# Row maxima of the first attention: a kept minimum with an SBUF mask instead of a mask product and a maximum

### Which function is being tuned?

```python
q, k, v = (split_heads(x @ W + b) for W, b in ((Wq, bq), (Wk, bk), (Wv, bv)))
att = jnp.einsum('bhtd,bhsd->bhts', q, k) * (1.0 / math.sqrt(Dh))
att = jnp.where(jnp.tril(jnp.ones((T, T), dtype=bool)), att, -jnp.inf)
att = jax.nn.softmax(att, axis=-1)            # needs the maximum of each row
o = jnp.einsum('bhts,bhsd->bhtd', att, v)
```

### What does the change do?

The product with the identity goes, and so do the copies on ScalarE that made its operands. The mask becomes an SBUF tile of 512 columns, 0 but for the last 128, which hold the causal triangle. VectorE's maximum becomes one `tensor_tensor_reduce`: it adds the mask to the scores, multiplies by -1, writes the result back over the scores in PSUM, and keeps the minimum in the column of `nmx`.

```diff
-        identr = sb("identr", [P, P], F32R)
-        cmask = sb("cmask", [P, 3 * P], F32R)
+        cmask = sb("cmask", [P, T])
...
-            g_.memset(tri, 0.0).then_inc(const_p, 1)
+            g_.memset(cmask[:], 0.0).then_inc(const_p, 1)
...
-            g_.affine_select(out=tri[:, P:2 * P], in_=tri[:, P:2 * P], compare_op=ALU.is_ge, fill=MASKED, base=0,
+            g_.affine_select(out=cmask[:, T - P:], in_=cmask[:, T - P:], compare_op=ALU.is_ge, fill=MASKED, base=0,
...
-            a.activation(identr[:], ident[:], ACT.Copy).then_inc(const_a, 1)
-            act.wait_ge(const_g, 1)
-            a.activation(cmask[:], tri, ACT.Copy).then_inc(const_a, 1)
...
             def maxima(b, r):                                   # VectorE
+                if b == 0 and r == 0:
+                    dve.wait_ge(const_g, 1)
...
-                    v.tensor_reduce(out=nmx[:, g % 2, column:column + 1], in_=ps[:, MXB[count % 2], 0:(qt + 1) * P],
-                                    axis=AX.X, op=ALU.max, negate=True).then_inc(max_ready, 1)
+                    scores = ps[:, MXB[count % 2], 0:(qt + 1) * P]
+                    v.tensor_tensor_reduce(out=scores, in0=scores, in1=cmask[:, (NT - 1 - qt) * P:], scale=-1.0, scalar=-MASKED,
+                                           op0=ALU.add, op1=ALU.min, accum_out=nmx[:, g % 2, column:column + 1]).then_inc(max_ready, 1)
...
             def maxima(b, r):                                   # TensorE
-                if b == 0 and r == 0:
-                    pe.wait_ge(const_a, 2)
...
-                    mm(bank[:, 0:columns], q4[:, head, qt * P:(qt + 1) * P], k4[:, head, 0:columns], start=True, stop=False)
-                    mm(bank[:, columns - 2 * P:columns], identr[:], cmask[:, 0:2 * P] if qt else cmask[:, P:3 * P],
-                       start=False, stop=True).then_inc(mx_ps, 1)
+                    mm(bank[:, 0:columns], q4[:, head, qt * P:(qt + 1) * P], k4[:, head, 0:columns], start=True, stop=True).then_inc(mx_ps, 1)
```

More of the change, by code:

```diff
@@ L213, in first_layers @@
         ones = x3[:, DK, 0:P]
-        tri = gw[:, 0, 0:3 * P]
         ps = ctx.enter_context(nc.psum_tensor("psA", [P, 8, BANK], F32))
@@ L224, in first_layers @@
         const_g = sem("const_g")
-        const_a = sem("const_a")
         const_p = sem("const_p")
```

### Where does the old version spend its time?

One profiled execution on the slowest core, in us unless ns is written; L12 is line 12 of the kernel. 1 busy time (PEld: TensorE's weight loads), 2 busy tenths in 40 slices (PEclk: granted clock), 3 DMA queues, 4 the chain that ended last, 5 costly groups with the idle time before them and its releaser, 6 DMA issues.

```text
span 3135.6 us, 47123 instructions
## 1 busy us (share of the span) xinstructions
PE 2941.9 (94%) x14690; PEld 2279.0 (73%) x14690; DVE 2444.6 (78%) x6473; ACT 1556.6 (50%) x3726; POOL 1477.1 (47%) x2111
## 2 busy tenths in 40 slices
PE   7989999999776799999999999999999999999996
PEld 4566666666443588888888888888888888888775
DVE  4566687677553598888888888888888888888886
ACT  2457666766654244444444444444444444444454
POOL 1223444444433155455555555455555555555555
PEclk8999999999987799999999999999999999999998
DMA  3222212221110311110101010110111010101111
GB/s 123 84 70 69 94 56 66 96 69 47 36 68 24 131 39 43 58 41 28 71 28 41 27 71 28 41 58 31 38 58 41 28 71 28 41 28 71 34 41 61
DMA packets 62281, 170.70 MB, mean 54 GB/s; under 512 B 12496, under 2 KB 26064, under 8 KB 51408
## 3 DMA queue, kind: packets, MB, share of 16 engines
q1 hardware_dynamic: 62032, 167.69, 15.3%
HBM read 131.73 MB, written 35.39 MB: 53 GB/s over the span
## 4 chain that ended last, share of the span: by engine, by line
PE 61%; DVE 4%; issue 1%; ACT 1%; POOL 1%; ACTq 0%; POOLq 0%; DVEq 0%
PE psB L1743 52%; PE psB L1826 6%; PE psB L1816 3%; DVE vacc L1606 1%; DVE pTB L1655 1%; DVE room L1606 0%; DVE vacc L1602 0%; DVE nmaxB L1649 0%; DVE statsC L1712 0%; DVE rounds L1645 0%; POOL total L1443 0%; DVE room L1602 0%; ACT pTB L1525 0%; ACT late L1556 0%; DVE late L77 0%
## 5 line engine op out<-in xcount | busy, mean ns | idle before, releaser
L1743 PE MATMUL psB<-whl,rounds 128*128 128x512 f32 x6144 | 1446.7, 391 | 6.2 <-DVE vacc L1606 3.9
L1743 PEld LDWEIGHTS psB<-whl,rounds 128*128 128x128 f32 x6144 | 1148.4, 188 | 247.8 <-DVE vacc L1606 6.7
L1506 ACT ACTIVATE room<-psB,go 128x256 f32<-128x256 f32 x1024 | 422.0, 471 | 351.3 <-PE psB L1743 347.5
L1443 POOL TENSOR_TENSOR total<-room 128x256 f32<-128x256 f32 x256 | 189.3, 739 | 782.7 <-ACT room L1506 773.0
L1606 DVE SCALAR_TENSOR_TENSOR vacc<-psB,gs,vacc 128x128 f32<-128x128 f32 x1536 | 434.9, 342 | 30.2 <-PE psB L1743 28.6
L1443 POOL TENSOR_TENSOR total<-total,room 128x256 f32<-128x256 f32 x512 | 388.2, 758 | 86.9 <-ACT room L1506 29.6
L773 DVE TENSOR_REDUCE nmx<-psA 128x1 f32<-128x128 f32 (+3 forms) x512 | 245.1, 485 | 226.8 <-PE psA L1009 224.6
L1516 ACT ACTIVATE rounds<-vsum 128x128 fp32r<-128x128 f32 x256 | 79.6, 311 | 449.9 <-DVE vsum L1641 449.9
L599 ACT ACTIVATE room<-psA 128x384 f32<-128x384 f32 (+1 forms) x384 | 197.8, 522 | 115.0 <-PE psA L1032 97.2
L1606 DVE SCALAR_TENSOR_TENSOR room<-psB,go,room 128x256 f32<-128x256 f32 x512 | 222.0, 474 | 27.8 <-PE psB L1743 27.8
L1008 PE MATMUL psA<-rounds 128*128 128x256 f32 (+2 forms) x512 | 220.6, 432 | 20.9 <-DMA rounds<-rounds 13.2
(11 more groups left out here) (189 smaller groups left out, 4692.7 us busy)
## 6 DMA issues: line engine op xcount, KB each, us to landing
rounds<-routed_input SPq DMA_DIRECT2D x65, 1024.0 KB, 4.8
rounds<-split_heads SPq DMA_DIRECT2D x384, 64.0 KB, 2.3
room<-in_wf SPq DMA_DIRECT2D x8, 2304.0 KB, 10.0
split_heads<-raw SPq DMA_DIRECT2D x30, 512.0 KB, 2.8
routed_input<-xhl SPq DMA_DIRECT2D x8, 1024.0 KB, 4.2
x_in<-in_x SPq DMA_DIRECT2D x8, 512.0 KB, 4.2
x<-in_x SPq DMA_DIRECT2D x8, 512.0 KB, 4.7
routed_residual<-x SPq DMA_DIRECT2D x8, 512.0 KB, 2.6
```

Source lines behind the costliest of these rows:

```text
L1443: g.tensor_tensor(out=total[:], in0=weighted[:, 0, :] if k == 1 else total[:], in1=weighted[:, k, :], op=ALU.add).then_inc(added, 1)
L1506: a.activation(weighted[:, k, :], ps[:, RING + c % NRING, e * D:(e + 1) * D], ACT.Copy, scale=go[:, t, 2 * pair + e:2 * pair + e + 1]).the ...
L1743: last = mm(out, stationary(s), moving(m), start=(k == 0), stop=(k == n - 1))
```

### What were the times without the change?

| | |
|---|---|
| time, median of 3 runs | 3143.86 us (3143.39 to 3143.93) |
| the profiled execution: its own time | 3137.28 us |
| the profiled execution: span in the trace | 3135.6 us |
| busy, share of the span: PE (TensorE) | 2941.9 us, 94% |
| DVE (VectorE) | 2444.6 us, 78% |
| ACT (ScalarE) | 1556.6 us, 50% |
| POOL (GpSimd) | 1477.1 us, 47% |
| the row maxima: 512 reductions on DVE (L773) | 245.1 us busy, 27.6 to 804.8 us of the span |
| the mask products: 512 on PE (L1009) | 27.1 to 804.5 us of the span |

### Faster or slower?

Run time went down by 0.76%.

| | before | after |
|---|---|---|
| time, median of 4 runs | 3143.62 us (3142.27 to 3143.93) | 3116.75 us (3115.56 to 3121.55) |
| ratio to before | | 0.9924, 95% interval 0.9912 to 0.9936 |
| profiled execution: span | 3135.6 us | 3113.8 us |
| DVE busy in the span | 2444.6 us | 2460.6 us |
| last transpose of row maxima starts | 808.3 us | 785.3 us |

A forecast was written before the change was run, and what follows sets the result against it. The prediction took TensorE to bound the first 805 us, busy 141 of 150 us. Keeping about 35 of 61 us and losing 5 to the clock gave 3143.9 - 35 + 5 = 3114 us, range 3070 to 3158 us.

The forecast's parts named there:

- Removed: at least 512 x 0.12 = 61 us, all on the engine that sets the pace: First 805 us, TensorE: 512 mask products go, each worth at least its 0.12 us start-to-start spacing, 61 us in all.
- Added: 0.11 us of VectorE work per step, 57 us: VectorE's maxima: 56 ns for the second source, as much again for PSUM write and kept minimum; 57 us in all.
- Part of that turns into waits of TensorE, so that a little over half of the 61 us stays: Between products and maxima: program order and only two banks turn part of VectorE's added work into TensorE waits; about 35 us stays.
- A less busy TensorE loses clock, 5 us: TensorE in the first 805 us: less busy, it may be granted less clock (0.96 at 86 of 100 us busy); 5 us off.
- The other side: the new instruction costs 0.2 us more and makes VectorE the pace, 3160 us: Row-maxima stage: 102 us more on VectorE, products' time becomes waits, clock falls towards 0.96; about 3160 us; slower by over 0.2%: 0.20.

### Why was the prediction right in its time and wrong in its reasons?

The main cause of the 0.76% is that 512 mask products left TensorE. With the products taken out and VectorE's old reduction kept, so that the mask was left out of the maxima, the kernel took 0.9918 of the time before, as the whole change did with 0.9924. With the products kept and the new instruction put in, it took 1.0002.

That 512 products of some 0.1 us brought so little can be added up from the profiles of the stage, that is, from the start to the last transpose of row maxima. The column on the clock is an estimate: in slices of 1 us, TensorE's busy time times the share of the clock that it was not granted, which comes to 15.4 us in the kernel before and 26.3 us after. It takes work at half the clock to last twice as long; the transposes shown further down lasted 1.8 times as long. The column on work is the change of busy time without that.

| us, against | work at full clock | lower clock | no matmul running | stage |
|---|---|---|---|---|
| the change (before) | -51.0 | +10.9 | +17.1 | -23.0 |
| products out, old reduction kept (before) | -47.5 | +4.1 | +18.7 | -24.7 |
| the product issued twice (before) | +55.6 | -7.2 | -12.7 | +35.7 |
| 384 products elsewhere (changed kernel) | +39.8 | -8.5 | -9.9 | +21.4 |

By this a product is 0.09 to 0.11 us of TensorE's work, and between a third and somewhat over half of that is made up for, in waits first and in the clock second. Each row is one profiled execution; with only the instruction exchanged the clock's term moved by 1.8 us (17.2 against 15.4), so it is rough by about that.

- *The time.* 3114 us was forecast, 3070 to 3158 as the range; 3116.75 us was measured. The agreement is luck: the products were put at 61 us and brought 24 to 26, and the new instruction was put at 26 us handed back and cost about 1. The two errors cancelled, so the time is no support for the reasoning.
- *Removed: at least 512 x 0.12 = 61 us, all on the engine that sets the pace.* This step failed. The 0.12 us from start to start is what a product occupies inside an unbroken row of products; it was taken for the least that its removal brings, as if the engine that sets the pace never waited. Removal brought 24 us with the old reduction by the medians, 26 by the ratio, 0.05 us each. Issuing the product twice cost 35 us, 0.07 us each. A product of the same width put elsewhere into the changed kernel cost 0.05 us each. Of the 61 us, 10 were not there at full clock (51.0 by the table), 11 came back because the clock was lower, and 17 because TensorE reached sooner the waits that it has in any case; 23 stayed.
- *Added: 0.11 us of VectorE work per step, 57 us.* This was too large: the stage shows 12.4 us more busy time, and with only the instruction exchanged 19 us. The second source and the write to PSUM cost 9 ns at 128 columns and 15 ns at 512 (294 and 696 ns against 285 and 681), and the 140 ns of the read-out run while the next instruction has started. The Trainium skill states that an operation that also writes out its accumulator is two instructions, the main one and a read (VectorE: DVE Perf Modes, "Two Vector instructions with no wait between them"); the trace agrees, with 512 read-outs.
- *Part of that turns into waits of TensorE, so that a little over half of the 61 us stays.* Of the 61 us 27 stayed in the end, against 35 forecast, but the reason was false. The waits of the load before the score product for the maxima grew from 32.1 to 49.2 us, but with the old reduction they grew to 44.2 us too. Exchanging the instruction alone cost 0.6 us (-2 to +4). VectorE waits for scores often enough to take in most of its added work: 224.6 us in the kernel before, 210.0 us with the instruction exchanged.
- *A less busy TensorE loses clock, 5 us.* The direction was right, the size too small: by the estimate above the lower clock took 11 us of TensorE's time. From 113 to 747 us the mean granted clock was 1.00 before, 0.98 after, and 0.98 too with the products out and the old reduction kept. No run took the clock by itself, so how much of the 11 us would have been waiting without it stays open.
- *The other side: the new instruction costs 0.2 us more and makes VectorE the pace, 3160 us.* It did not come: from pass to pass the instruction took 0.59 to 0.65 us at 512 columns, against 0.57 us. Nor did the 3160 us come from a sum: 102 us more on VectorE would have made 640 busy of the 808.6 us of the stage, still less than TensorE's 730.7.

What the forecast should have asked is what a product on TensorE is worth, not how long it lasts. The profile of before held a warning: TensorE was without a matmul for 77.9 of 808.6 us. That time is not fixed: it grew to 95.0 us when products left and shrank to 65.1 us when each was issued twice.

### What carries over to other kernels?

Price an instruction on the busiest engine by taking it away or doubling it, not by its spacing in an unbroken row: at 90% busy, with waits of many kinds spread over the stage, a product spaced 0.12 us from the next was worth 0.05 to 0.07 us. When a wait for another engine grows after a change, first ask whether the waiter came sooner; keeping the old instruction on the other engine showed here that 12 of 17 us of the growth had that cause. An agreement in the time does not confirm a sum of terms of opposite sign; each needs a kernel of its own.

### What did the runs show of the hardware that was not expected?

A `tensor_tensor_reduce` that reads PSUM and SBUF, writes its result over PSUM and keeps a minimum is hardly longer than a plain reduction of the same columns (696 against 681 ns at 512), and where VectorE has its next instruction ready, this mostly starts with the 140 ns read-out, not behind it, as at 384.18 and 384.83 us of the kernel after.

With the products gone, the granted clock fell in the middle of the stage too. Between 113 and 747 us the kernel before shows no slice of 1 us under the full clock, and the kernel with only the instruction exchanged two dips; the kernel after shows seven, and the one with the products out and the old reduction kept five. In the kernel after, four transposes took 0.60 us at 717.87 us; four others of the same line and shape took 1.09 us at 728.14 us, right behind a wait of 2.56 us:

```profile
717.87 0.60 PE L1053 MATMUL psA<-ident,oTs 128*128 128x128 f32 x4
...
728.14 1.09 PE L1053 MATMUL psA<-ident,oTs 128*128 128x128 f32 x4 [2.56 <-DVE o L783]
```
```profile
720.00:740.00 20.00, 16.16 (x99) 8.70 (x98) 15.30 (x49) 12.43 (x32) 8.65 (x15) 0.83 0.08 22
```

The 20 us around show a mean granted clock of 0.83. In slices of 1 us it stood at 1.00 up to 726 us, at 0.50, that is 1.2 instead of 2.4 GHz, from 727 to 732 us, and at 1.00 again from 733 us, so it fell during the wait and came back with TensorE at work again. The Trainium skill states that waits within a kernel can let the clock fall, so that the work behind them starts slow (TensorE: Matmul & The Clock Gate, "HAM oscillation — how this bites in real kernels"); the durations here agree.
